# Self-attention's last group transposed without its division, its sums as matrix products with ones, divided behind its heads

**Trace summary.** How to read it: one execution, slowest core, us unless ns; L and a number is a source line. 1 busy time by engine, 2 the same in 40 slices (tenths; PEclk the granted TensorE clock), 3 DMA queues, 4 the chain that set the end, 5 groups by cost and what they waited for, 6 DMA issues and landing times.

```text
span 70.8 us, 1603 instructions; the slowest of 8 cores (69.5 to 70.8 us)
## 1 busy us (share of the span) xinstructions
PE 63.7 (90%) x594; PEld 54.3 (77%) x594; DVE 34.2 (48%) x96; ACT 33.6 (48%) x124; POOL 15.6 (22%) x23
## 2 busy tenths in 40 slices
PE   5984949997989999999999997999999999979960
PEld 5974627996978989849778982999656989959950
DVE  0002799942920029797960037069997300470540
ACT  0600299950280335989639404027986529220700
POOL 7996002000300000368500002000386000110000
PEclk9999999999999999999999999999999999999999
DMA  0879999899999999999997100000000000000001
GB/s 2 252 81 280 343 272 263 175 292 263 292 280 252 240 357 336 326 244 305 243 329 243 35 0 0 0 0 0 0 0 0 9 0 0 0 0 9 0 0 46
DMA packets 7463, 10.22 MB, mean 144 GB/s; under 512 B 832, under 2 KB 5984, under 8 KB 7456
## 3 DMA queue, kind: packets, MB, share of 16 engines
q1 hardware_dynamic: 7264, 9.93, 49.8%
q10 hardware_dynamic: 192, 0.19, 0.9%
HBM read 10.03 MB, written 0.08 MB: 143 GB/s over the span
## 4 chain that ended last, share of the span: by engine, by line
PE 75%; DMA 7%; ACT 6%; DVE 4%; issue 2%; POOL 1%; SPq 1%
PE bank L418 14%; PE bank L318 8%; PE bank L364 8%; PE bank L278 8%; DMA first_k<-in_first_k 7%; PE bank L352 7%; PE bank L379 6%; ACT probs L662 6%; PE bank L395 5%; PE bank L310 4%; PE bank L302 3%; PE bank L290 3%; PE bank L295 2%; PE bank L643 2%; DVE nmax L775 2%
## 5 line engine op out<-in xcount | busy, mean ns | idle before, releaser
L662 ACT ACTIVATE probs<-bank,nmax 128x77 f32<-128x77 f32 (+1 forms) x40 | 13.3, 354 | 4.5 <-DVE nmax L775 4.4
L971 POOL TENSOR_TENSOR probs<-probs,recip 128x308 f32<-128x308 f32 (+1 forms) x9 | 7.5, 853 | 19.6 <-DVE recip L794 19.5
L418 PE MATMUL bank<-nT,w 128*128 128x128 f32 x80 | 10.2, 280 | 0.0
L418 PEld LDWEIGHTS bank<-nT,w 128*128 128x128 f32 x80 | 9.3, 191 | 0.6 <-issue 0.2
L318 PEld LDWEIGHTS bank<-ident,probs 128*77 128x77 f32 (+1 forms) x60 | 6.8, 147 | 3.0 <-POOL probs L971 1.8
L775 DVE TENSOR_REDUCE nmax<-bank 128x4 f32<-128x308 f32 (+2 forms) x16 | 7.9, 514 | 1.9 <-PE bank L302 1.6
L318 PE MATMUL bank<-ident,probs 128*77 128x128 f32 (+1 forms) x60 | 8.6, 277 | 0.1
L662 ACT ACTIVATION_READ_ACCUMULATOR probs<-bank,nmax 128x1 f32 x40 | 8.5, 213 | 0.0
L975 POOL TENSOR_TENSOR rstd<-mv,half 128x1 f32<-128x1 f32 x3 | 1.7, 553 | 21.8 <-DVE mv L855 21.8
L290 PE MATMUL bank<-const-float32-0.0 128*128 128x128 f32 x32 | 5.7, 351 | 0.8 <-PEq L1027 0.8
L364 PE MATMUL bank<-wo,oT 128*128 128x160 f32 x40 | 6.1, 304 | 0.0
(11 more groups left out here) (102 smaller groups left out, 101.5 us busy)
## 6 DMA issues: line engine op xcount, KB each, us to landing
w<-in_w SPq DMA_DIRECT2D x5, 640.0 KB, 8.1
wo<-in_wo SPq DMA_DIRECT2D x2, 800.0 KB, 13.2
wv<-in_wv SPq DMA_DIRECT2D x1, 1280.0 KB, 17.3
wk<-in_wk SPq DMA_DIRECT2D x1, 768.0 KB, 7.4
wk<-in_wk SPq DMA_DIRECT2D x2, 256.0 KB, 8.1
w<-in_w SPq DMA_DIRECT2D x1, 400.0 KB, 6.6
tails<-in_tails SPq DMA_DIRECT2D x6, 64.0 KB, 4.1
bias<-in_bias SPq DMA_DIRECT2D x1, 320.0 KB, 7.4
```

What stands on the lines that cost most here:

```text
L418: return nc.tensor.matmul(dst[:, n * TOK:n * TOK + TOK], w1[:, w, col:col + 128], nT[:, :], start=False, stop=last)
L662: done = nc.scalar.activation(probs[:, g, c], bank("S", a, tile)[:, j * keys:j * keys + keys], ACT.Exp, bias=nmax[:, a, g, first + j:first ...
L971: nc.gpsimd.tensor_tensor(p, p, recip[:, a, g, :].unsqueeze(2).broadcast_to([128, 4, keys]), ALU.mult).then_inc(norm_done, 1)
```

**Starting point.**

- time, median of 3: 72.4 us (72.13 to 72.73)
- the profiled execution: its time: 72.61 us
- its span, slowest core: 70.8 us (cores 69.5 to 70.8)
- TensorE busy: 63.7 us, 90%
- VectorE, ScalarE busy: 34.2 us, 48%; 33.6 us, 48%
- GpSimd busy: 15.6 us, 22%
- chain that ended last, by engine: PE 75%, DMA 7%, ACT 6%, DVE 4%, issue 2%, POOL 1%, SPq 1%
- granted TensorE clock: 1.0, all cores (one 0.998)

**Task.**

```python
def _attention(x, ctx, wq, wk, wv, wo, bo):        # HEADS 20, DHEAD 64
    sim = jnp.einsum('bhid,bhjd->bhij', q, k) * SCALE
    attn = jax.nn.softmax(sim, axis=-1)
    out = jnp.einsum('bhij,bhjd->bhid', attn, v)
    out = out.transpose(0, 2, 1, 3).reshape(B, N, INNER)
    return out @ wo + bo
...
x = _L0_xattn_ref(x, ctx_2048, ...)                # cross-attention, heads of 8
n = _layer_norm(x, ln1_g, ln1_b)
x = x + _attention(n, n, ...)                      # a = 1, self-attention
n = _layer_norm(x, ln2_g, ln2_b)
x = x + _attention(n, context, ...)                # a = 2
x = _geglu_ff(_layer_norm(x, ln3_g, ln3_b), ...) + x
```

**Patch.** Group 4 of self-attention is no longer divided before it is transposed. Its exponentials are made without sums; its transposes move ahead of the residual and of group 3's. Its sums over the keys come from four matmuls of a tile of ones with the transposed exponentials (`sums_behind`), laid out like the third visit's result. VectorE takes their reciprocal (128x256) and multiplies the third visit's result by it on its way to `oT`, in place of ScalarE's copy. The third visit now runs ahead of the second.

```diff
-BY_VECTOR = ((1, 4),)
+BEHIND = (1, 4)
...
-        ((6, 4, 3), [("AV", 1, n) for n in range(PAIRS)]), ((2,), [("OUT", 1)]),
+        ((6, 4, 3), [("AV", 1, n) for n in range(PAIRS)]), ((2,), [("OUT", 1)]), ((5,), [("SUM", 1)]),
...
         def is_normed(a, g):
-            return (divided[a], 1) if (a, g) in BY_VECTOR else (norm_done, ...)
+            return exps_done(a, g) if (a, g) == BEHIND else (norm_done, ...)
...
+            def sums_behind():
+                a, g = BEHIND
+                one = nc.const_aps.tensor_like(1.0, v1[:, 0:HD1])
+                free("SUM", 1)
+                for n, m in enumerate(pair_blocks(PAIRS - 1)):
+                    for odd in range(2):
+                        r, (_, j) = 64 * odd, place_of(a, 2 * m + odd)
+                        done = nc.tensor.matmul(bank("SUM", 1)[r:r + 64, n * TOK:n * TOK + TOK], one, probs_t[a][:, g, j * TOK:j * TOK + TOK], start=True, stop=True)
+                done.then_inc(*fills("SUM", 1))
@@ TensorE @@
             turn(1, 2)
+            turn(1, 4)
+            residual(1)
             turn(1, 3)
-            residual(1)
...
             heads(1, 0)
-            turn(1, 4)
+            pe.wait_ge(*is_drained("T", 1, 4))
+            sums_behind()
+            pe.wait_ge(*is_drained("T", 1, 2))
+            pe.wait_ge(*is_drained("V1", 2))
+            free("AV", 1, 2)
+            heads(1, 2)
             pe.wait_ge(*is_drained("T", 1, 3))
-            pe.wait_ge(*is_drained("T", 1, 2))
             pe.wait_ge(*is_drained("V1", 1))
             free("AV", 1, 1)
             heads(1, 1)
-            pe.wait_ge(*is_drained("T", 1, 4))
-            pe.wait_ge(*is_drained("V1", 2))
-            free("AV", 1, 2)
-            heads(1, 2)
@@ ScalarE @@
-                                                    bias=..., accum_out=total[...])
+                                                    bias=..., accum_out=total[...] if (a, g) != BEHIND else None)
...
+            turned(1, 4)
             turned(1, 3)
-            turned(1, 4)
-            for pair in range(PAIRS):
+            for pair in range(PAIRS - 1):
                 heads(1, pair)
@@ VectorE @@
+            def divide_behind():
+                blocks = pair_blocks(PAIRS - 1)
+                width = len(blocks) * TOK
+                dve.wait_ge(*is_filled("SUM", 1))
+                nc.vector.reciprocal(recip_behind[:, :], bank("SUM", 1)[:, 0:width]).then_inc(*drains("SUM", 1))
+                dve.wait_ge(*is_filled("AV", 1, 2))
+                dve.wait_ge(*is_drained("SUM", 1))
+                nc.vector.tensor_tensor(oT[:, blocks[0]:blocks[-1] + 1, :], bank("AV", 1, 2)[:, 0:width].rearrange("p (m t) -> p m t", t=TOK),
+                                        recip_behind[:, :].rearrange("p (m t) -> p m t", t=TOK), ALU.mult).then_inc(*drains("AV", 1, 2))
...
             turned(1, 1)
-            reciprocals(1, 4)
-            divide(1, 4)
             turned(1, 2)
+            divide_behind()
             normalise(1)
```

More of the change, by code:

```diff
@@ L148, in two_layers @@
         own_mask = sb("own_mask", [128, 4])
+        recip_behind = sb("recip_behind", [128, 2 * TOK])
         k0, k0_tail = sb("k0", [128, 4 * CTX]), sb("k0_tail", [128, 4 * CTX])
@@ L184, in two_layers @@
         exp_done, summed, recip0, spread0, divided0 = (sem(n) for n in ("exp_done", "summed", "recip0", "spread0", "divided0"))
-        divided = {a: sem(f"divided{a}") for a in (1, 2)}
         stats_done, centred_done, rstd_done, z_done = sem("stats_done"), sem("centred_done"), sem("rstd_done"), sem("z_done")
@@ L215, in is_normed, with nth_recip @@
         def is_normed(a, g):
-            return (divided[a], 1) if (a, g) in BY_VECTOR else (norm_done, sum((a0, g0) not in BY_VECTOR for a0 in (1, 2) for g0 in range(GROUPS) if (a0, g0) <= (a, g)))
+            return exps_done(a, g) if (a, g) == BEHIND else (norm_done, sum((a0, g0) != BEHIND for a0 in (1, 2) for g0 in range(GROUPS) if (a0, g0) <= (a, g)))
+        def nth_recip(a, g):
+            return sum((a0, g0) != BEHIND for a0 in (1, 2) for g0 in range(GROUPS) if (a0, g0) <= (a, g))
         TAIL_LOADS = {WQ1: 3, WK1: 3, WQ2: 4, WFF: 4, WV1: 3}
@@ L662, in exps @@
                         done = nc.scalar.activation(probs[:, g, c], bank("S", a, tile)[:, j * keys:j * keys + keys], ACT.Exp,
-                                                    bias=nmax[:, a, g, first + j:first + j + 1], accum_out=total[:, a, g, first + j:first + j + 1])
+                                                    bias=nmax[:, a, g, first + j:first + j + 1], accum_out=total[:, a, g, first + j:first + j + 1] if (a, g) != BEHIND else None)
                     done.then_inc(*drains("S", a, tile))
@@ L968, in divide @@
                 keys = KEYS[a]
-                pool.wait_ge(recip_done, nth(a - 1, g))
+                pool.wait_ge(recip_done, nth_recip(a, g))
                 p = probs[:, g, 0:4 * keys].rearrange("p (j n) -> p j n", n=keys)
```

**Forecast.** The prediction took TensorE to bound the kernel from self-attention's transposes to the output projection. Its terms, -0.37 - 0.17 + 0.5, summed to nothing within 0.2 us: 72.4 us, range 72.0 to 72.9.

**Outcome.** Change in run time: -0.49%.

| | before | after |
|---|---|---|
| time, median of 20 runs each | 72.39 us | 72.16 us |
| ratio | 1 | 0.9951, 95% interval 0.9928 to 0.9975 |
| profiled execution: time, span of the slowest core | 72.61, 70.8 us | 71.64, 69.9 us |
| first scores of self-attention to output projection | 13.24 us | 13.08 us |
| from there to the last addition | 29.75 us | 29.75 us |

What follows compares the result with a forecast made beforehand.

Steps and rivals of the forecast that it cites:

- TensorE bounds this stretch; group 3's turn waits 0.37 us for GpSimd's division.: Self-attention's transposes to output projection: waits lie almost wholly on TensorE; group 3's weight loads idle 0.37 us before GpSimd's division ends.
- This wait closes, -0.37.: Before group 3's transposes: group 4's undivided transposes and the residual fill TensorE's wait for GpSimd, saving 0.37 us.
- The switch from heads to the late turn of group 4 is saved, -0.17.: At group 4's late transposes: they cost 0.59 us for 0.42 us of weight loads, so 0.17 us is saved.
- The sums cost 0.50 us, 8 passes at 0.062.: Products with ones on TensorE: 4 matmuls, 8 passes at 0.062 us, add 0.5 us, all on the path.
- The work taken from ScalarE and VectorE was not ahead of TensorE; group 4 will be ready by its new place.: Dropped accumulator reads, reciprocal and product were off the path; group 4's turn, possible only at about 34.45 us, finds it ready.
- its slower side: Reciprocal over 3.4 us, or group 4's turn waits 0.3 us: 72.9 to 73.3 us; slower by over 1%, chance 0.09.
- The reciprocal and the multiply on VectorE fit.: Before the last four output passes: VectorE's new 128x256 work has 3.8 us, from about 37.3 to 41.1, and should fit.

Runs made afterwards that it cites:

- the new tile alone: The kernel before with only the new, unused SBUF tile of 128x256 floats added; ratio 0.999 (0.9955 to 1.0025).

**Why the prediction missed.**

The prediction said 72.4 us and no change, as it had the idle time that TensorE would lose equal to the passes that it would gain; the kernel took 72.16 us against 72.39, ratio 0.9951 (0.9928 to 0.9975). The cause of the gain is that TensorE, the engine that sets the end here, lost more idle time by the new order than the sums by products with ones cost it. In the stretch from self-attention's first scores to its output projection, 13.24 us before and 13.08 after, the new order removes 0.60 us (the change with the old order of turns and visits took 13.68) and the sums add 0.44 (without them 12.64). The order gains this only with ScalarE's four accumulator reads gone: with them kept the stretch was 13.44.

- *TensorE bounds this stretch; group 3's turn waits 0.37 us for GpSimd's division.* Right. With turns and visits put back in the old order, the wait came back at 0.36 us.
- *This wait closes, -0.37.* Partly: with group 4's turn and the residual in it, 0.28 us is gained up to the first visit. The rest is a new wait: group 4's weight loads start 0.05 us behind its last exponential, and TensorE's loads stand idle for 0.06 to 0.10 us before them on the eight cores.
- *The switch from heads to the late turn of group 4 is saved, -0.17.* This is the step that failed. The late turn's own gain was nearly as foretold, 0.59 us in its old place against 0.44 in its new one, so 0.15. But a turn between two visits costs a change out and a change back, and only the first was counted. The second stood hidden in the 1.46 us of the 24 passes behind the late turn; after the change they take 1.31. One full-array matmul moved between a visit of heads and the sums, with no work added, made the stretch 0.34 us longer.
- *The sums cost 0.50 us, 8 passes at 0.062.* Mis-sized by the same fault: 0.062 was worked out from rows that held the idle time of the change. By themselves the passes take 0.055, and the sums 0.44 us.
- With the terms as measured, the wait, the change out, the change back and the sums, the sum is -0.28 - 0.15 - 0.15 + 0.44 = -0.14 us in place of nothing. Timelines on all eight cores give -0.16. The change back and the sums' 0.06 make it faster than foretold; the part of the wait that stayed, 0.09, goes the other way and hid some of it.
- *The work taken from ScalarE and VectorE was not ahead of TensorE; group 4 will be ready by its new place.* The second half was nearly right (it waited the 0.06 to 0.10 us above, and not the 0.3 that the prediction named as its slower side) and the first misleading. With ScalarE still reading the accumulator for group 4, in the new order, the stretch was 13.44 us, slower than before the change, as group 4's turn waited 0.44 us for the last exponential. These four reads were not on the path before, but the new order puts the last exponentials on it. Nor could the residual alone have filled the wait: moved one step earlier in the kernel before, it made the kernel slower, ratio 1.0038 (1.0013 to 1.0062), since its PSUM bank was held by the last scores and it waited 0.46 us for ScalarE to read them.
- *The reciprocal and the multiply on VectorE fit.* Right: 1.76 and 0.42 us, done at 38.81 us, where the last four passes of the projection were due at about 37.79 + 2.33 = 40.1.

The weight loads of the kernel before show the change out and the change back, ahead of the late turn and behind it (start, us, engine, line, operation, [idle before it]):

```profile
36.66 0.42 PEld L318 LDWEIGHTS bank<-ident,probs 128*128 128x128 f32 x4 [0.17 <-issue]
...
37.25 1.29 PEld L352 LDWEIGHTS bank<-probs_t,v 128*64 128x64 f32 x24 [0.17 <-issue]
```

In both kernels, from the turns to the output projection, the weight loads sit idle for 0.17 us wherever 128x128 products follow 128x64 ones or the other way round, and for nothing between sums and heads, which are alike. The Trainium skill, page "TensorEngine Tiling (Array Packing)", section "Key Properties", says: "Changing tiling mode (not just tile) drains the TensorE". These traces agree with it by where the 0.17 us stand; that they are such a drain no run here shows.

The size: the traces explain 0.14 to 0.16 us, and the first measurement says 0.35 by its ratio (0.18 to 0.52), 0.28 by the means of all its runs and 0.23 by the medians. Measured once more the same kernel had a ratio of 0.998 (0.9961 to 0.9998), 0.14 us, as the traces have it; all that lies behind the stretch takes 29.75 us in both kernels, and the new tile alone changes nothing (0.999, 0.9955 to 1.0025). The first scores came at 24.59 us before and 24.27 after on the mean of the cores, but at 24.35, 24.59 and 24.71 in three variants of the kernel after that differ from it only behind that point (the old order, the residual moved, the sums left out). So the gain that has a shown cause is 0.16 us; that the rest is scatter of the time before the first scores is likely, not shown.

Two things stay open: what the third visit's place ahead of the second is worth by itself, and what closing the wait for GpSimd would be worth in the kernel before. The run for the second, with the residual earlier and in a bank that is free sooner, fell where the clock was 0.81 and no wait was left.

**What to carry to other kernels.**

When a piece is moved from between two blocks of another kind of matmul, count the change on both sides, and take the price of a pass from a block that has no change in it. Before work is moved forward to fill a wait, ask which engine's last step releases it and its PSUM bank: here a wait for GpSimd would have been traded for one on ScalarE, had ScalarE not been spared its accumulator reads as well. Such a gain hangs on the clock too: in two kernels traced on a chip that granted TensorE 0.81 of full speed in this stretch, the waits for GpSimd and for the last exponential were not there.

**What the runs showed of the hardware.**

- A VectorE reciprocal of 128x256 from PSUM took 1.76 us, a multiply of the same size with one operand in PSUM 0.42 us; the reciprocal of 128x4 had taken 0.17.
- Four exponentials of 128x128 with accumulator reads end 0.35 us later than four without (1.19 us without), some 0.09 us each, though the reads, of 0.19 to 0.27 us each, overlap the next exponential in the records.
- On one chip the profiled core of the kernel with the reads kept had TensorE busy in all of the time from 20 to 30 us, at a granted clock of 1.00 and then 0.95 of full speed, and from 30 to 42 us at 0.81, between its two levels of 1.2 and 2.4 GHz. The kernel before took 74.2 us there and 72.35 to 72.74 us on the others, where the traces show a clock of 1.0 in this stretch.
